# Expert outputs added to the result by accumulating transfers, beside a new routing and a new repair

### What does this kernel compute?

```python
x = x + tanh(g_xattn) * xattn(layernorm(x), ctx, ctx, ..., mask, topk=32)   # softmax over each row's 32 largest scores
x = x + tanh(g_ffn) * moe(layernorm(x), gate_w, wi_gate, wi_up, wo)

def moe(x):                                   # N = 4096 rows, capacity = 640
    probs = softmax(x @ gate_w.T)
    p, idx = top_k(probs, 2);  p = p / sum(p)
    for k in range(2):
        pos = rank of the row among those with the same expert in choice k
        valid = pos < capacity                # later rows are dropped
        h = silu(x @ wi_gate[idx[k]].T) * (x @ wi_up[idx[k]].T)
        out += where(valid, p[k] * (h @ wo[idx[k]].T), 0)
```

### What does the change do?

Each dispatched row grows from 256 to DX = 260 words: the two choices' weights stand in words 256 and 257, the row's token number in the last. A slot that gets no row keeps a blank one, zero but for a last word that as a number lies beyond all tokens, so that its add is skipped. x1 goes straight to `out`. ACT scales each half chunk by the weight while it copies y, and POOL adds the halves to `out` with two accumulating indirect transfers per chunk, LATE = 2 chunks behind its loop; there are XB = 4 row buffers. The routing's counts and slots are now worked out in NG = 4 groups of two batches (`mark`, `places`, `slots`: gaps and one-hots, two PE products into `ps_n`, some 15 small operations). `combine` goes.

```diff
 attend
-            sp.wait_ge(set0, 4)
+            sp.wait_ge(blank_ready, 1)
+            sp.wait_ge(consts, 1)
...
-                sp.dma_start(scr["disp_z"][I], zeros[:]).then_inc(zeroed, 16)
+                if I % 2 == 0:
+                    sp.dma_start(scr["disp_z"][I // 2], blank[:]).then_inc(blanked, 16)
...
+            nc.gpsimd.memset(blank[:].rearrange("p (r c) -> p r c", c=pl.DX)[:, :, pl.DX - 1:pl.DX], 1.0
 repair
+        def flagged_in_turn(eng, first, then, last):
+            n = number_of(eng)
+            with eng.If(n > 0):
+                first(*tile_at(eng, 1))
+                with eng.If(n > 1):
+                    with eng.Fori(1, n) as i:
+                        then(tile_at(eng, i + 1), tile_at(eng, i))
+                last(*tile_at(eng, n))
...
+            def step(tile, ahead):
+                scores(*tile)
+                values(*ahead)
+            flagged_in_turn(pe, scores, step, values)
...
+                    if r == pl.ROUNDS - 1 and ahead is not None:
+                        take_out()
                     link(V.match_replace(work[:], top[:, 8 * r:8 * r + 8], work[:] if r else s[:], TAKEN))
+                if ahead is not None:
+                    normalise(*ahead)
                 take(dve, expd)
                 dve.sem_inc(again, 1)
...
+            def take_out():
                 take(dve, out_ready)
+                dve.sem_inc(v_free, 1)
                 V.tensor_copy(outT[:], ps_o[0:VW, :]).then_inc(out_sb, 1)
 route
-                sp.dma_start(scr["x1"][b], x1[:, bass.ds(b * QT, QT), :]).then_inc(x1_kept, 16)
+                sp.dma_start(out[b].rearrange("(t p) d -> p t d", p=P), x1[:, bass.ds(b * QT, QT), :]).then_inc(x1_kept, 16)
...
+            nc.gpsimd.memset(sofar[:, 0], 0.0).then_inc(added, 1)
+            for g in range(NG):
+                pool.wait_ge(hot, g + 1)
+                for t in range(g * GT, (g + 1) * GT):
+                    pool.wait_ge(added, t + 1)
+                    nc.gpsimd.tensor_tensor(sofar[:, t + 1], sofar[:, t], onehot[:, t], ALU.add).then_inc(added, 1)
+                pool.wait_ge(slots_done, g + 1)
+                for t in range(g * GT, (g + 1) * GT):
+                    for k in range(K2):
+                        pool.indirect_dma_start(
+                            out=scr["disp"], out_offset=bass.IndirectOffsetOnAxis(ap=slot_to[:, t, k:k + 1], axis=0),
+                            in_=xn[:, t, :], in_offset=None, bounds_check=ROWS - 1, oob_is_err=False).then_inc(sent, 16)
...
                 outputs(b, u, start)
                 if not (start and b == 0):
                     logits(b - 1, 1 - u, start and b == 1)
+                if b and b % GB == 0:
+                    places(b // GB - 1)
...
                     choose(b - 1, 1 - u, start and b == 1)
+                if b and b % GB == 0:
+                    mark(b // GB - 1)
                 norm(b, u, start)
+                if b and b % GB == 0:
+                    slots(b // GB - 1)
 experts
+            def add_rows(C):
+                pool.wait_ge(y_sb, RT * (C + 1))
+                if C:
+                    pool.wait_ge(added, 16 * RT * C)
+                for r in range(RT):
+                    pool.indirect_dma_start(
+                        out=out.rearrange("b s d -> (b s) d"),
+                        out_offset=bass.IndirectOffsetOnAxis(ap=xin[:, C % XB, r, DX - 1:DX].bitcast(U32), axis=0),
+                        in_=y[:, C % 2, r, :], in_offset=None, bounds_check=pl.N - 1, oob_is_err=False,
+                        compute_op=ALU.add).then_inc(added, 16)
+            for n in range(3):
+                cut_weight(0, n)
+            for C in range(E * NCH):
+                e, c = divmod(C, NCH)
+                if C >= LATE:
+                    add_rows(C - LATE)
+                if c >= NCH - 3 and e + 1 < E:
+                    cut_weight(e + 1, c - NCH + 3)
+            for C in range(E * NCH - LATE, E * NCH):
+                add_rows(C)
...
+            def load_rows(C):
+                if C >= XB:
+                    sp.wait_ge(added, 16 * RT * (C - XB + 1))
+                sp.dma_start(xin[:, C % XB], scr["disp_c"][C].rearrange("(r p) d -> p r d", p=P)).then_inc(x_in[C % XB], 16)
...
+                if e + 1 < E and c == 0:
+                    load_weight(e + 1, 0)
+                    load_weight(e + 1, 1)
+                if e + 1 < E and c == NCH - 1:
+                    load_weight(e + 1, 2)
...
+            def weigh(C):
                 act.wait_ge(y_full, C + 1)
+                if C >= 2:
+                    act.wait_ge(added, 16 * RT * (C - 1))
+                for r in range(RT):
+                    k = (C % NCH * RT + r) * P // CAP
+                    nc.scalar.activation(y[:, C % 2, r, :], ps_y[C % 2][:, r * D:(r + 1) * D], ACT.Identity,
+                                         scale=xin[:, C % XB, r, D + k:D + k + 1]).then_inc(y_sb, 1)
```

More of the change, by code:

```diff
@@ L919, in tile, with normalise, step, finish @@
                                        ).then_inc(probs, 1)
+                dve.sem_clear(own)
+            def take_out():
                 take(dve, out_ready)
+                dve.sem_inc(v_free, 1)
                 V.tensor_copy(outT[:], ps_o[0:VW, :]).then_inc(out_sb, 1)
+            def normalise(I, t, j):
                 take(dve, out_turned)
                 link(V.reciprocal(rden[:], ps_u[:, DK:DK + 1]))
[L924 to L931, removed]
+                link(V.tensor_scalar(attn[:, (I // G) * QT + t, bass.ds((I % G) * (HG * DK) + j * DK, DK)], ps_u[:, 0:DK], rden[:], None, ALU.mult))
+            def step(tile, ahead):
+                select(*tile, ahead)
+            def finish(I, t, j):
+                count[0] = 0
+                take_out()
+                normalise(I, t, j)
+            flagged_in_turn(dve, select, step, finish)
+def route(nc, pl, io, scr, out, keep):
     B, QT, TT, D, E, KD = pl.B, pl.QT, pl.TT, pl.D, pl.E, pl.KD
-    GD = pl.HG * pl.DK
     CAP, K2 = pl.CAP, 2
     ROWS = E * K2 * CAP
-    attn, x1, slot_to, slot_from, weight = (keep[n] for n in ("attn", "x1", "slot_to", "slot_from", "weight"))
+    GB = 2
+    GT = GB * QT
+    NG = B // GB
+    C = K2 * E
+    attn, x1 = keep["attn"], keep["x1"]
+    DX = pl.DX
     with ExitStack() as ctx:
@@ L972, in route @@
         onehot = sb("r_onehot", [P, TT, K2, E])
-        before = [sb(f"r_before{i}", [P, TT, K2, E]) for i in range(2)]
-        place = sb("r_place", [P, TT, K2, E])
+        sofar = sb("r_sofar", [P, TT + 1, K2, E])
+        place = sb("r_place", [P, GT, K2, E])
         at = sb("r_at", [P, TT, K2])
@@ L978, in route @@
         tmp = sb("r_tmp", [P, TT, K2])
+        gap = sb("r_gap", [P, TT])
         e2 = sb("r_e2", [P, TT])
@@ L1048, in _ @@
                                     pattern=[[1, P]], channel_multiplier=-1).then_inc(made, 1)
[L1050 to L1069, removed]
-            pool.wait_ge(slots_done, 2)
-            for n in range(TT):
-                for k in range(K2):
-                    pool.indirect_dma_start(
-                        out=scr["disp"], out_offset=bass.IndirectOffsetOnAxis(ap=slot_to[:, n, k:k + 1], axis=0),
-                        in_=xn[:, n, :], in_offset=None, bounds_check=ROWS - 1, oob_is_err=False).then_inc(sent, 16)
+            nc.gpsimd.memset(sofar[:, 0], 0.0).then_inc(added, 1)
[10 more added lines that the diff above has]
+                            in_=xn[:, t, :], in_offset=None, bounds_check=ROWS - 1, oob_is_err=False).then_inc(sent, 16)
             pool.wait_ge(sent, 16 * TT * K2)
@@ L1232, in step, with mark @@
                     choose(b - 1, 1 - u, start and b == 1)
+                if b and b % GB == 0:
+                    mark(b // GB - 1)
                 norm(b, u, start)
+                if b and b % GB == 0:
+                    slots(b // GB - 1)
+            def mark(g):
+                n = slice(g * GT, (g + 1) * GT)
+                nc.vector.tensor_tensor(gap[:, n], best[:, n, 1], best[:, n, 0], ALU.subtract).then_inc(e_in, 1)
+                link(nc.vector.tensor_copy(chosen[:, n], which[:, n, 0:K2]))
+                for k in range(K2):
+                    ins = nc.vector.tensor_tensor(onehot[:, n, k, :], lane[:].unsqueeze(1).broadcast_to([P, GT, E]),
+                                                  chosen[:, n, k:k + 1].broadcast_to([P, GT, E]), ALU.is_equal)
+                ins.then_inc(hot, 1)
@@ L1244, in _ @@
             V = nc.vector
-            link(V.tensor_copy(chosen[:], which[:, :, 0:K2]))
-            for k in range(K2):
-                ins = V.tensor_tensor(onehot[:, :, k, :], lane[:].unsqueeze(1).broadcast_to([P, TT, E]),
-                                      chosen[:, :, k:k + 1].broadcast_to([P, TT, E]), ALU.is_equal)
-            ins.then_inc(hot, 1)
-            link(V.tensor_tensor(tmp[:, :, 0], best[:, :, 1], best[:, :, 0], ALU.subtract))
-            V.memset(before[0][:, 0:1], 0.0).then_inc(e_in, 1)
```

(11 more changed lines are left out.)

275 lines of the change are left out of this document (111 added, 164 removed).

### What did one profiled run look like?

The page is one execution under the profiler, slowest core; times in us unless marked ns, Lnnn a source line. Parts: engine busy times, 40 slices in busy tenths (PEclk is TensorE's granted clock), DMA queues, the critical chain, the costliest instruction groups (busy, mean ns, idle before and its releaser), DMA issues. The chain is left out here.

```text
span 3369.4 us, 64915 instructions
## 1 busy us (share of the span) xinstructions
PE 2526.4 (75%) x17711; PEld 1590.3 (47%) x17712; DVE 2730.0 (81%) x20227; ACT 1440.1 (43%) x1942; POOL 1863.3 (55%) x1381
## 2 busy tenths in 40 slices
PE   7827788777778787877787877724705999999990
PEld 5413333333333333333333333313605999999990
DVE  6739999999999999999999999754705666666753
ACT  2215666666666666666666666501101222222220
POOL 1018888888888888888888888600172111111107
PEclk9868999999999999999999999955757999999995
DMA  6870212111121111212112111011222111122106
GB/s 200 249 183 25 53 32 62 32 44 50 32 62 32 47 47 32 62 32 47 47 32 62 32 46 48 1 40 42 76 95 101 65 60 61 49 69 70 67 30 192
DMA packets 141931, 219.60 MB, mean 65 GB/s; under 512 B 22433, under 2 KB 103585, under 8 KB 138497
## 3 DMA queue, kind: packets, MB, share of 16 engines
q1 hardware_dynamic: 116608, 171.43, 18.5%
q0 software_dynamic: 9472, 29.37, 2.8%
q10 hardware_dynamic: 15488, 14.68, 1.3%
HBM read 142.02 MB, written 73.40 MB: 64 GB/s over the span
## 5 line engine op out<-in xcount | busy, mean ns | idle before, releaser
L564 DVE MAX8 a_cand<-a_sc 128x8 f32<-128x43 f32 (+1 forms) x12288 | 1723.7, 215 | 49.8 <-ACT a_sc L505 49.7
L664 POOL TENSOR_SCALAR a_side<-a_sc,a_top 128x1024 bf16<-128x1024 f32 x512 | 1455.0, 2842 | 334.9 <-DVE a_top L598 329.9
L505 ACT COPY a_sc<-a_ps_s 128x1024 f32<-128x1024 f32 x512 | 518.2, 1012 | 780.6 <-POOL a_side L664 720.1
L516 ACT ACTIVATE a_pT<-a_ps_e 128x1024 f32<-128x1024 f32 x512 | 526.5, 1028 | 13.4 <-PE a_ps_e L436 9.7
L415 PE MATMUL a_ps_s<-a_ks,a_qs 96*128 96x512 bf16 x1024 | 320.1, 395 | 246.7 <-ACT a_sc L505 193.6
L429 PE MATMUL a_ps_e<-a_qs,a_ks 99*128 99x512 bf16 x1024 | 316.1, 391 | 179.6 <-ACT a_pT L516 179.0
L468 PE MATMUL a_ps_o<-a_pT,a_vs 128*32 128x512 f32 x2048 | 428.0, 692 | 1.1 <-ACT a_pT L516 1.1
L1351 POOL TENSOR_TENSOR e_wl<-e_raw,e_wh 128x2048 fp32r<-128x2048 f32 x24 | 110.5, 4603 | 521.7 <-DVE e_wh L1488 521.7
L1391 PE MATMUL e_ps_gu<-e_xh,e_wl 128*128 128x256 f32 x1280 | 364.2, 285 | 5.9 <-DVE e_xl L1471 4.0
L1393 PE MATMUL e_ps_gu<-e_xh,e_wh 128*128 128x256 f32 x1280 | 363.4, 284 | 0.0
L1392 PE MATMUL e_ps_gu<-e_xl,e_wh 128*128 128x256 f32 x1280 | 363.4, 284 | 0.0
(11 more groups left out here) (206 smaller groups left out, 4120.4 us busy)
## 6 DMA issues: line engine op xcount, KB each, us to landing
scr_v<-p_vp SPq DMA_DIRECT2D x32, 512.0 KB, 5.9
a_vs<-scr_v SPq DMA_DIRECT2D x32, 512.0 KB, 5.8
a_mask<-in_mask SPq DMA_DIRECT2D x32, 512.0 KB, 6.6
scr_k<-p_kp SPq DMA_DIRECT2D x96, 128.0 KB, 2.4
a_ks<-scr_k SPq DMA_DIRECT2D x32, 384.0 KB, 4.5
a_qs<-scr_q SPq DMA_DIRECT2D x192, 64.0 KB, 5.2
scr_disp<-a_zeros SPq DMA_DIRECT2D x32, 320.0 KB, 7.0
e_xin<-scr_disp SPq DMA_DIRECT2D x40, 256.0 KB, 2.7
```

The costliest lines, as they stand in the source:

```text
L505: nc.scalar.copy(sc[:, T % 4, :], ps_s[:]).then_inc(copied, 1)
L516: nc.scalar.activation(pT[:, 2 * n:2 * n + 2, :].rearrange("p k q -> p (k q)"), ps_e[:], ACT.Exp).then_inc(expd, 1)
L564: ins = nc.vector.max(c[:, 8 + n:8 + n + 7 * CH + 1:CH], sc[:, T % 4, pl.cut[n]:pl.cut[n + 1]])
L664: nc.gpsimd.tensor_scalar(side[:, T % SIDES, :], sc[:, T % 4, :], top[:, T // TILES % 2, T % TILES, pl.TOPK - 1:pl.TOPK], None, ALU.is_lt) ...
```

### How long did it take before?

| | us |
|---|---|
| median of three runs | 3369.7 |
| the profiled execution | 3371.2 |
| its span in the trace | 3369.4 |
| PE, DVE, ACT, POOL busy | 2526, 2730, 1440, 1863 |

### Faster or slower?

The edit saved 2.6% of the run time.

The changed kernel took 3282.3 us (median of 4 runs, 3278.1 to 3283.5) against 3369.0 us of the kernel before: ratio 0.974, 95% interval 0.972 to 0.976. The forecast was 3252 with a range from 3212 to 3290, so the direction and the range held, and 30 us of the expected gain are missing. The profiled execution has a span of 3281.7 us against 3369.4.

The account below looks back on a forecast made before the run. Stages run one after another, each bound by its own chain, the experts by PE. The terms +1 - 15 - 50 + 29 - 83 = -118 took the profiled 3371.2 us to 3253, forecast as 3252 on the median's footing, range 3212 to 3290.

Parts of the forecast that it names:

- Start: Start of attention: SP's first loads wait for POOL's longer memsets and a longer first blank transfer, +1 us.
- Repair: Repair, five tiles: a tile's tail overlaps the next tile's selection, SP's loads being late next; -15 us, bounds -8 and -30.
- 10.6 + 1.0 + 1.5 + 8.5: Repair's period, 21.6 us: release of v, its issue, SP's loop, then from q's issue to `copy_predicated`.
- Routing: Routing and scatters: 48 of 64 scatters hidden in the loop, three boundaries at 6.1 us each; -50 us, bounds -40 and -60.
- Experts: Experts' chunks: 21 weight cuts moved behind the adds hold DVE's cast of h; +29 us, bounds 0 and 60.
- 0.66 + 0.8 = 1.5: Experts, price per cut: 0.66 us lost in one chunk seen, plus 0.8 because moved cuts end later.
- End: After PE's last product: only last activations, adds, 4 us of landing and 1.3 for the end; -83 us, bounds -77 and -85.
- (a): Experts: cuts cost nothing, as DVE catches up under PE's buffers or the cut finds a gap; 3223 us, chance 0.16.
- (b): Experts: POOL's issues are stretched beside DVE's casts, delaying the third cut past the next expert's start; +15, 3267 us, chance 0.08.
- (c): Routing gains little, each boundary costing 15 us; about 3280, or 3295 with the repair's gain gone too; chance 0.08.
- (d): Experts: serial adds, each waiting for the last landing; gain used up at 19 us of landing, 3491 at 22; chance 0.06.
- (e): Experts: the stage does not overlap as written, say adds run only at the end; about 3350 us, chance 0.01.

### Why was the prediction right, and which of its steps was not?

**Start, +1, measured +2.8.** It can't be told: in the seven profiles of kernels with the changed attention stage the repair began between 2188.0 and 2192.5 us, in the two with the old one at 2189.6 and 2191.4. The memset itself went from 0.64 to 1.19 us, and the first product of the attention was 0.46 later.

**Repair, -15, measured -18.1.** Right in its mechanism and nearly in size. The third tile came 21.58 us after the second, as the 10.6 + 1.0 + 1.5 + 8.5 of the prediction said, and the second 14.0 after the first instead of 15.8: DVE's loop between them costs 0.8 and not 2. That SP was what was late is shown by the run with v behind the loads.

**Routing, -50, measured -46.7** (-43 to -47 over the profiles). The price of a boundary, 10.6 from the last statistic to the next residual, was measured at 10.9, 10.4 and 10.1. The stretch is 3.8 us longer than the sum, in three places. The last one-hots end 121.5 us after the stage's start, where the sum has 119.3: the boundaries cost 6.6 each and not 6.1 (the run with one group). What POOL still had to do for the third group, put at 1.4, was 2.6: the additions, the wait for the slots and 16 scatters fill 27.4 us a group, as long as the two batches take, so the last group's additions begin 2.6 us after its one-hots were there. And 0.4 is behind that. In the other profiles the stretch is up to 4 us longer, and that lies ahead of the first batch's statistics, which come 17.6 to 21.3 us after the stage's start.

```profile
2436.95 0.36 DVE L1288 TENSOR_TENSOR r_onehot<-r_lane,r_chosen 128x64 f32<-128x64 f32 x2
...
2438.97 0.97 POOL L1108 DMA_INDIRECT scr_disp<-r_xn,r_slot_to  x1 [0.30 <-issue]
2439.96 2.34 POOL L1104 TENSOR_TENSOR r_sofar<-r_sofar,r_onehot 128x16 f32<-128x16 f32 x8
```

**Experts, +29, measured +53.9.** This is the step that failed, in size. The mechanism, the cause and the count of 21 were right: the cuts, moved behind the adds, hold DVE, and moving them back takes away all of it. Its sign came out otherwise than written: not 21 casts of 3 to 4.5 us, but 20 subtractions and one cast, of 5.5 to 6.1. The price of a cut was put at 0.66 + 0.8 = 1.5, and is 2.6, for two reasons. An add's issue was costed as a scatter, 0.97, but takes 1.55. And the sum reckoned by where a cut ends, while what decides is how long DVE is held: the one hold in its rows, 3.52, was cut short because it began 1.25 us into its cut, and the moved cuts catch DVE at their start, so that 5.4 us of hold stand against the 2.7 that PE's buffers cover. Read so, the rows would have given 4.62 - 2.6 = 2.0 with the scatter's issue. On top of it come 9 us for the drops of the clock, which no step had. The stated upper bound, 60, covered the outcome by another way: it let the whole of a hold of 3.2 us reach PE, where of 5.4 only 2.6 do.

The trace of the kernel before had what the price needed. It has seven held casts: four of 2.05 to 2.27 us, which cost the chunk nothing, and three of 3.39 to 3.70, which cost 0.7 to 1.2. So 1.9 to 2.6 us of a hold were free, and the rest was paid. One of the four, and the two that the prediction's rows leave out (their chunks took 17.70, 18.90 and 18.54):

```profile
2689.59 2.05 DVE L1476 CAST e_hh<-e_h 128x256 fp32r<-128x256 f32 x1
...
3045.13 3.39 DVE L1476 CAST e_hh<-e_h 128x256 fp32r<-128x256 f32 x1
...
3134.18 3.70 DVE L1476 CAST e_hh<-e_h 128x256 fp32r<-128x256 f32 x1
```

**End, -83, measured -79.6.** Three terms were off, and two of them cancel. The last add starts 4.2 us after PE's last product, not 2.8, since the last pair waits for the pair before to land. It lands in 2.7, less than the median of 3.7, where 4 was written. But from there to the end of the span 4.5 us pass, where 1.3 was written: the trace has POOL in a drain instruction at the end of its block for 4.1 of them (3277.32 to 3281.44), which doesn't count as busy. The kernel before has the like where its routing ends, 5.3 of the 7.2 us between the last scatter and the next stage.

```profile
3272.59 1.55 POOL L1402 DMA_INDIRECT out<-e_y,e_xin  x1 [2.98 <-DMA out<-e_y,e_xin]
3274.44 1.55 POOL L1402 DMA_INDIRECT out<-e_y,e_xin  x1 [0.31 <-issue]
...
out<-e_y,e_xin POOLq DMA_INDIRECT x80, 3.7
```

**The rivals.** (a) did not happen, but its time, 3223, is near what the kernel with the cut first took (3218.2). Of (b), the issue is longer, but not by DVE: it is 1.55 beside DVE's steps and at the very end, where DVE is idle, alike. The Trainium skill ("SBUF — State Buffer", the section on two separate sides) has such issues wait while DVE runs an fp32 copy in a two-port mode; no run shows it: 38 of the 80 issues overlap a cast of `e_hh` of some 0.3 us, and all 80 take 1.53 to 1.64; whether these casts run in such a mode the trace doesn't tell. (c) is out: the routing gained 46.7. (d) is out by its price: the adds land in 3.7 us, not in 19, and the next pair never waits but at the end. The same transfers without the adding land in 2.4 and take 0.98 to issue, so that adding costs a factor of 1.5 to 1.6, where the Trainium skill ("Collectives: The Full Stack", the section on the bandwidth ceiling and the fold count) has half the rate for the adding step of a ring of three or more ranks. (e) is out too: 78 of the 80 adds are issued before PE's last product ends.

**What stays open.** Why a chunk without a cut takes 17.52 us in every kernel with the changed experts' stage and 17.71 in both with the old one; PE's products stand about a nanosecond closer (118.6 ns from start to start against 119.9). It is 7 us in favour of the change, and no run was made for it. Open too is why one stall is followed by the lower clock and the next of the same length isn't.

### What carries over to other kernels?

Ask of an instruction that is moved not only when it now ends but what will be running beside it: here POOL's subtraction stopped DVE's fp32 cast and subtraction on SBUF until it ended, and it cost nothing where DVE had only waits and steps with an operand in PSUM. Count such a stall as the hold less what the next engine has in front of it at that moment (2.6 to 2.8 us here), and add something for the matmul clock that may fall after it (9 us in 21 stalls here). Where a load waits for a buffer, put the loads that need no such wait ahead of it in the queue: here that was worth 16 us.

### What did the runs show of the hardware?

- Cutting POOL's instruction into four at the same place gave DVE no turn between them: one DVE step was held for 6.16 us, over four pieces of some 1.4.
- Not only the cast is held but also a subtraction with both operands in SBUF (5.78 us instead of 0.41), while DVE's products with an operand in PSUM kept their 0.42 beside the cut (21 of them in the kernel with the cut first, 42 in the kernel before).
- A step whose record begins 0.3 us before that of POOL's cut was held as well (2753.58 against 2753.92), to the cut's end. Behind a transfer's issue, where these cuts stand, POOL's records overlap, so that which of the two really began first isn't shown.
- An accumulating indirect transfer of 128 rows of 1 KB: 1.55 us to issue and 3.7 to land; the same without adding 0.98 and 2.4.
- Behind the last of these transfers POOL's closing drain took 4.1 us with adding and 6.6 without, past the landing of the last.
- A stall of PE of 2.3 us was followed, in some chunks and not in others, by products at the lower clock level, which made the chunk some 1.5 us longer (with stalls of 2.7, up to 2.8 longer).
